# Lead of an attention block fed from three accumulator bank pairs, with its first loads and first tiles handed out differently

### What does this kernel compute?

```python
def reference(x, ctx, g_xattn, g_ffn, w_gate_up, w_down):
    x = x + tanh(g_xattn[0]) * causal_attention(layernorm(x), ctx, ctx)   # 16 heads, scale 0.25
    h = layernorm(x)
    gate, up = split(quant_dequant(h) @ quant_dequant(w_gate_up).T)      # round(v / s), s = max|v| / 127 of each row
    hq = quant_dequant(silu(gate) * up)
    return x + tanh(g_ffn[0]) * (hq @ quant_dequant(w_down).T)
```

### Which lines change?

The units of the lead are grouped (0, 1), (2), (3, 4), (5, 6), in place of (0, 1), (2, 3), (4, 5), (6), with the turns of tiles distributed anew between them and masks issued ahead; the multiplications on zeros go from 20 to 9 in the lead. The first pair of x tiles is loaded as two halves, one on each DMA queue, and the last two loads of ctx go to the other queue. ScalarE copies the first two tiles of keys into their padded places (GpSimd did), and issues the load of w_down behind these copies. Of the first two tiles of queries VectorE normalises one and GpSimd the other (VectorE did both). VectorE does the third batch's statistics before the row maxima, and paddings and the third identity move in GpSimd's order. Left out below are the names of the four semaphores that come in.

```diff
@@ -43,10 +43,10 @@
 TURNS = {
     "start": [("k", 0), ("k", 1)],
     "first": [("q", 0), ("q", 1)],
-    ("lead", 0): [("k", 2), ("q", 2)],
-    ("lead", 1): [("q2", 0), ("k", 3)],
-    ("lead", 2): [("q", 3)],
-    ("lead", 3): [("q2", 1)],
+    ("lead", 0): [("k", 2)],
+    ("lead", 1): [("q", 2)],
+    ("lead", 2): [("q2", 0), ("k", 3)],
+    ("lead", 3): [("q", 3), ("q2", 1)],
     ("slot", 0): [("k", 4)],
     ("slot", 1): [("q2", 2), ("s", 3)],
     ("slot", 2): [("q", 4), ("w", 3)],
@@ -68,7 +68,7 @@
 }
 
 
-KEEP = {"start": 8, ("lead", 0): 2, ("lead", 1): 3, ("lead", 2): 4, ("lead", 3): 3, ("slot", 16): 2}
+KEEP = {"start": 7, ("lead", 3): 2, ("slot", 16): 2}
 JOBS = [job for jobs in TURNS.values() for job in jobs]
 
 
...
@@ -250,8 +250,11 @@
 
         @block.sync
         def _(sp):
-            for b in range(B):
+            sp.dma_start(x_sb[:, 0, :], x_t[:, 0, :]).then_inc(s["x_in0"], 16)
+            for b in range(1, B):
                 sp.dma_start(x_sb[:, 2 * b:2 * b + 2, :], x_t[:, 2 * b:2 * b + 2, :]).then_inc(s[f"x_in{b}"], 16)
+                if b > 1:
+                    sp.dma_start(ctx_sb[:, 2 * b:2 * b + 2, :], ctx_t[:, 2 * b:2 * b + 2, :]).then_inc(s[f"ctx_in{b}"], 16)
             sp.dma_start(wgu_sb[:, :, :], wgu_t).then_inc(s["wgu_in"], 16)
             sp.dma_start(gates[:, 0:1], g_xattn.unsqueeze(0).to_broadcast([P, 1])).then_inc(s["gx_in"], 16)
             sp.dma_start(gates[:, 1:2], g_ffn.unsqueeze(0).to_broadcast([P, 1])).then_inc(s["gf_in"], 16)
@@ -279,7 +282,6 @@
             pool.affine_select(out=causal[:, :, :], in_=causal[:, :, :], compare_op=ALU.is_ge,
                                fill=MASKED, base=0, pattern=[[0, 4], [-1, P]],
                                channel_multiplier=1).then_inc(s["mask_made"], 1)
-            pool.tensor_scalar(ident_h[:, :], ident[:, :], 1.0, 0.0, ALU.mult, ALU.add).then_inc(s["ident_h_made"], 1)
 
             def k_padding(first, end):
                 pool.memset(k_pad[:, first:end, :, HD], 1.0).then_inc(s["k_padded"], 1)
@@ -325,19 +327,20 @@
                 pool.tensor_tensor(rstd2[:, two], rstd2[:, two], neg_half[:, :], ALU.pow).then_inc(s["rstd2_made"], 1)
 
             k_padding(0, 2)
-            k_copy(0)
-            k_copy(1)
+            k_padding(2, 4)
             rstd(0)
-            k_padding(2, T)
+            ln(1)
             k_copy(2)
             rstd(1)
             ln(2)
             k_copy(3)
+            rstd(2)
             ln(3)
+            pool.tensor_scalar(ident_h[:, :], ident[:, :], 1.0, 0.0, ALU.mult, ALU.add).then_inc(s["ident_h_made"], 1)
             pool.memset(wd_sb[:, :, I:IC * P], ROUND).then_inc(s["wd_padded"], 1)
             pool.memset(hr[:, :, I:IC * P], ROUND).then_inc(s["hr_padded"], 1)
+            k_padding(4, T)
             k_copy(4)
-            rstd(2)
             ln(4)
             k_copy(5)
             ln(5)
@@ -407,8 +410,12 @@
 
         @block.scalar
         def _(act):
-            for b in range(B):
+            act.dma_start(x_sb[:, 1, :], x_t[:, 1, :]).then_inc(s["x_in0b"], 16)
+            for b in range(2):
                 act.dma_start(ctx_sb[:, 2 * b:2 * b + 2, :], ctx_t[:, 2 * b:2 * b + 2, :]).then_inc(s[f"ctx_in{b}"], 16)
+            act.wait_ge(s["ctx_in0"], 16)
+            for n in range(2):
+                act.copy(k_pad[:, n, :, 0:HD], heads(ctx_sb[:, n])).then_inc(s["k_first"], 1)
             act.dma_start(wd_sb[:, :, 0:I], wd_t).then_inc(s["wd_in"], 16)
 
             job = [0]
@@ -571,6 +578,8 @@
             def stats(b):
                 dve.wait_ge(s[f"x_in{b}"], 16)
                 for t in range(2 * b, 2 * b + 2):
+                    if t == 1:
+                        dve.wait_ge(s["x_in0b"], 16)
                     dve.bn_stats(bn1[:, t], x_sb[:, t]).then_inc(s["stats1"], 1)
                 for t in range(2 * b, 2 * b + 2):
                     dve.wait_ge(s["stats1"], t + 1)
@@ -580,10 +589,10 @@
                 dve.tensor_scalar(rstd1[:, two], mv1[:, two, 1], LN_EPS, None, ALU.add)
                 dve.tensor_scalar(neg_mean[:, two], mv1[:, two, 0], -1.0, None, ALU.mult).then_inc(s["eps1"], 1)
 
-            def ln(n):
-                dve.wait_ge(s["rstd1_made"], n // 2 + 1)
-                dve.tensor_scalar(q_pad[:, n, :, 0:HD], heads(x_sb[:, n]), neg_mean[:, n:n + 1], rstd1[:, n:n + 1],
-                                  ALU.add, ALU.mult).then_inc(s["q_ln_made"], 1)
+            def ln_first():
+                dve.wait_ge(s["rstd1_made"], 1)
+                dve.tensor_scalar(q_pad[:, 0, :, 0:HD], heads(x_sb[:, 0]), neg_mean[:, 0:1], rstd1[:, 0:1],
+                                  ALU.add, ALU.mult).then_inc(s["q_ln_first"], 1)
 
             def w_scales(g):
                 first, end = SCALED[g]
@@ -672,13 +681,11 @@
                 scales_x(b)
 
             stats(0)
-            ln(0)
-            ln(1)
+            ln_first()
             stats(1)
+            stats(2)
             for k in range(LEAD):
                 row_max(k)
-                if k == 1:
-                    stats(2)
             post = [normalise, residual_1, centre, scale_x]
             for i in range(SLOTS):
                 row_max(LEAD + i)
@@ -800,7 +807,7 @@
                 return last
 
             def turn(step):
-                if step in KEEP:
+                if step in KEEP and step != "start":
                     keep_busy(KEEP[step])
                 for kind, n in TURNS[step]:
                     j = job[0]
@@ -812,15 +819,20 @@
                     if kind == "k":
                         if n == 0:
                             pe.wait_ge(s["ident_made"], 1)
-                        pe.wait_ge(s["k_padded"], 2 if n < 2 else 4)
-                        pe.wait_ge(s["k_ready"], n + 1)
+                        pe.wait_ge(s["k_padded"], 2 if n < 2 else 4 if n < 4 else 6)
+                        if n < 2:
+                            pe.wait_ge(s["k_first"], n + 1)
+                        else:
+                            pe.wait_ge(s["k_ready"], n - 1)
                         for c in range(4):
                             last = pe.transpose(to[:, c * P:(c + 1) * P], chunk(k_pad, n, c), ident[:, :])
                     elif kind in ("q", "q2"):
                         if kind == "q":
-                            pe.wait_ge(s["q_ln_made"], n + 1)
                             if n == 0:
+                                pe.wait_ge(s["q_ln_first"], 1)
                                 pe.wait_ge(s["q_padded"], 1)
+                            else:
+                                pe.wait_ge(s["q_ln_made"], n)
                         else:
                             pe.wait_ge(s["p1_free"], UNITS * (n // 2) + (UNITS if n % 2 else 2))
                         for c in range(4):
@@ -919,29 +931,36 @@
                                              start=False, stop=True, tile_position=(0, col), skip_group_check=True)
                 last.then_inc(s["probs_free"], 1)
 
+            def lead(*units):
+
+                for k in units:
+                    n = 2 * (k // UNITS) + P1[k % UNITS][0]
+                    pe.wait_ge(s["qT_made"], n + 1)
+                    pe.wait_ge(s["kT_made"], n + 1)
+                for r in range(4):
+                    for k in units:
+                        scores(k, r)
+
             pe.wait_ge(s["zeros_made"], 1)
-            turn("start")
+            keep_busy(KEEP["start"])
+            pe.wait_ge(s["ident_made"], 1)
             pe.wait_ge(s["mask_made"], 1)
             mask(0)
             mask(1)
+            turn("start")
+            mask(2)
             turn("first")
-            for p in range(3):
-                k = 2 * p
-                n = 2 * (k // UNITS) + P1[k % UNITS][0]
-                if p > 0:
-                    mask(k)
-                    mask(k + 1)
-                pe.wait_ge(s["qT_made"], n + 1)
-                pe.wait_ge(s["kT_made"], n + 1)
-                for r in range(4):
-                    scores(k, r)
-                    scores(k + 1, r)
-                turn(("lead", p))
+            lead(0, 1)
+            turn(("lead", 0))
+            lead(2)
+            turn(("lead", 1))
+            mask(3)
+            mask(4)
+            lead(3, 4)
+            turn(("lead", 2))
+            mask(5)
             mask(6)
-            pe.wait_ge(s["qT_made"], 3)
-            pe.wait_ge(s["kT_made"], 3)
-            for r in range(4):
-                scores(6, r)
+            lead(5, 6)
             turn(("lead", 3))
             for i in range(SLOTS):
                 k = LEAD + i
```

More of the change, by code:

```diff
@@ L212, in flamingo_gated_block @@
         ps_o3 = [ps_t[1], ps_t[0]]
-        s = {n: sem(n) for n in """x_in0 x_in1 x_in2 x_in3 ctx_in0 ctx_in1 ctx_in2 ctx_in3 gx_in gf_in wgu_in wd_in o_out0 o_out1 o_out2 o_out3
+        s = {n: sem(n) for n in """x_in0 x_in0b x_in1 x_in2 x_in3 ctx_in0 ctx_in1 ctx_in2 ctx_in3 gx_in gf_in wgu_in wd_in o_out0 o_out1 o_out2 o_out3
```

(2 more changed lines are left out.)

### What does the profiler show before the change?

One profiled execution on the slowest core, in us unless ns is written; L12 is line 12 of the kernel. 1 busy time (PEld: TensorE's weight loads), 2 busy tenths in 40 slices (PEclk: granted clock), 3 DMA queues, 4 the chain that ended last, 5 costly groups with the idle time before them and its releaser, 6 DMA issues.

```text
span 128.8 us, 3039 instructions
## 1 busy us (share of the span) xinstructions
PE 105.7 (82%) x1206; PEld 64.2 (50%) x1206; DVE 95.1 (74%) x181; ACT 75.6 (59%) x105; POOL 65.3 (51%) x97
## 2 busy tenths in 40 slices
PE   6869999799899989998998787979857567865570
PEld 2448665456577657765664463543523334433240
DVE  6497973899963559891489750499899999999942
ACT  0543312468556926856946458968705687999610
POOL 6758500178868211433111436237315994599960
PEclk9999999999999999999999999999999999999985
DMA  3999500000000000000000000000000001001132
GB/s 82 370 360 366 145 5 0 0 5 0 3 5 0 5 0 3 0 8 0 5 0 0 5 0 0 5 0 0 0 0 0 5 0 41 0 0 43 55 108 81
DMA packets 5325, 5.49 MB, mean 43 GB/s; under 512 B 576, under 2 KB 5056, under 8 KB 5312
## 3 DMA queue, kind: packets, MB, share of 16 engines
q1 hardware_dynamic: 3952, 3.54, 8.6%
q10 hardware_dynamic: 1360, 1.77, 3.9%
HBM read 4.26 MB, written 1.05 MB: 41 GB/s over the span
## 4 chain that ended last, share of the span: by engine, by line
PE 49%; DVE 25%; POOL 9%; ACT 6%; issue 5%; DMA 3%; DVEq 0%; POOLq 0%; ACTq 0%
PE psum L875 16%; DVE q_pad L611 9%; PE psum L827 5%; DVE qT L702 4%; PE psum L912 4%; POOL kT L362 4%; PE psum L862 3%; DMA ctx_sb<-in_ctx_dram 3%; PE psum L889 3%; DVE hmax L706 3%; PE psum L859 3%; DVE x L632 2%; PE psum L818 2%; PE psum L840 2%; ACT probs L457 2%
## 5 line engine op out<-in xcount | busy, mean ns | idle before, releaser
L611 DVE TENSOR_REDUCE q_pad<-psum 128x4 f32<-128x1024 f32 (+1 forms) x24 | 29.1, 1224 | 17.0 <-PE psum L875 16.8
L318 POOL TENSOR_SCALAR_AFFINE_SELECT probs<-probs 128x512 f32<-128x512 f32 (+1 forms) x24 | 18.9, 789 | 39.7 <-ACT probs L457 39.7
L457 ACT ACTIVATE probs<-psum 128x1024 f32<-128x1024 f32 x24 | 24.2, 1024 | 18.8 <-PE psum L889 11.2
L875 PE MATMUL psum<-kT,qT 17*128 17x128 f32 (+1 forms) x256 | 24.1, 341 | 1.0 <-ACT qT L437 0.8
L875 PEld LDWEIGHTS psum<-kT,qT 17*128 17x128 f32 x256 | 16.8, 185 | 7.1 <-issue 6.4
L362 POOL TENSOR_TENSOR kT<-kT,qT 128x704 f32<-128x704 f32 x7 | 11.8, 1681 | 10.7 <-ACT kT L503 10.6
L889 PE MATMUL psum<-qT,kT 17*128 17x256 f32 x128 | 16.3, 402 | 0.8 <-ACT probs L457 0.8
L437 ACT COPY qT<-psum 128x512 f32<-128x512 f32 x16 | 9.1, 586 | 11.2 <-PE psum L827 10.8
L1010 PE MATMUL psum<-w1T,xqT 128*128 128x512 bf16 (+1 forms) x48 | 10.7, 362 | 5.3 <-DVE qT L702 4.5
L702 DVE TENSOR_TENSOR qT<-psum,sw_row 128x1408 f32<-128x1408 f32 x8 | 12.9, 1614 | 0.0
L827 PE MATMUL psum<-ident,q_pad 128*128 128x128 f32 x64 | 9.6, 280 | 1.6 <-issue 0.8
(11 more groups left out here) (96 smaller groups left out, 195.7 us busy)
## 6 DMA issues: line engine op xcount, KB each, us to landing
wgu_sb<-in_L_ffn_w_gate_up_dram SPq DMA_DIRECT2D x1, 1408.0 KB, 12.2
ctx_sb<-in_ctx_dram ACTq DMA_DIRECT2D x4, 256.0 KB, 5.4
x_sb<-in_x_dram SPq DMA_DIRECT2D x4, 256.0 KB, 5.0
out_dram<-o_sb SPq DMA_DIRECT2D x8, 128.0 KB, 1.7
wd_sb<-in_L_ffn_w_down_dram ACTq DMA_DIRECT2D x1, 704.0 KB, 9.2
gates<-in_g_xattn_dram SPq DMA_DIRECT2D x1, 0.5 KB, 11.9
gates<-in_g_ffn_dram SPq DMA_DIRECT2D x1, 0.5 KB, 7.3
```

Of the source, the lines that this page charges most:

```text
L318: pool.affine_select(out=ap, in_=ap, compare_op=ALU.is_ge, fill=0.0, base=0, pattern=[[0, n_blocks], [1, P]], channel_multiplier=-1).then_ ...
L457: act.activation(probs[:, j % RING, :], p2_pair(j), ACT.Exp, scale=SCALE).then_inc(s["probs_made"], 1)
L611: dve.tensor_reduce(to, ps, AX.X, ALU.max, negate=True).then_inc(s["p1_free"], 1)
L875: last = pe.matmul(to, rows(qT, row)[:, n, c, :], keys, start=False, stop=(r == 3), skip_group_check=True)
```

### How long did it take before?

| what | before |
|---|---|
| time, median of 3 runs (range) | 130.91 us (130.84 to 131.86) |
| the profiled execution: its own time, its span | 130.65 us, 128.8 us |
| busy over the span: TensorE, VectorE, ScalarE, GpSimd | 105.7, 95.1, 75.6, 65.3 us |
| first scores of the lead start | 9.31 us |
| seventh row maximum of the lead starts, takes | 19.65 us, 1.23 us |
| mask of the first slot starts | 20.93 us |
| granted TensorE clock, 0 to 110 us and 110 to 129 us | 1.00 and 0.89 |

### What did the forecast say?

The prediction took VectorE's row maxima to set the end of the lead; 1.1 us (statistics) + 0.4 us (waits) + 0.5 us (start) gave 2.0 us at the first slot, nearly all reaching the end: 129.1 us, range 128.3 to 130.7 us.

### What happened to the run time?

Change in run time: -1.2%.

| what | before | after |
|---|---|---|
| time, median of 4 runs (range) | 130.88 us (130.13 to 131.86) | 128.99 us (128.74 to 129.34) |
| profiled execution: its own time, its span | 130.65, 128.8 us | 129.0, 127.3 us |
| first scores of the lead start | 9.31 us | 8.61 us |
| mask of the first slot starts | 20.93 us | 19.19 us |
| last row maximum of pass 1 starts | 73.22 us | 71.36 us |

After over before is 0.988, with a 95% interval of 0.9836 to 0.9924: 1.2% faster. Of the 1.74 us at the first slot's mask, 0.70 us are an earlier start and 1.04 us a shorter lead. The slots hand the gain on: the last row maximum is 1.86 us earlier.

A forecast was written before the change was run, and what follows sets the result against it.

The forecast's parts named there:

- the end is set by VectorE's row maxima: In the lead: seven maxima at some 1.2 us set the end; moving the third batch's statistics ahead gains about 1.1 us.
- Waits between the maxima: VectorE in the lead: three maxima run without a wait, two waits of about 0.3 us stay, some 0.4 us less.
- The earlier start: First scores of the lead: one tile normalised, not two, gives up to 0.96 us; after load and copy costs 0.5 us.
- Nearly all reaches the end: Slots behind the first: maxima, masks and exponentials move with it, so nearly all of the 2.0 us reaches the end.
- a lower clock with fewer zeros: TensorE in the lead: 11 fewer multiplications on zeros lower the clock, about 132.4 us; slower by over 1%: 0.09.

### Why was the prediction right, and where its reasons were wrong?

The forecast was 129.1 us (128.3 to 130.7), faster by over 1% with a chance of 0.73; measured were 128.99 us against 130.88 us, a ratio of 0.988 (0.9836 to 0.9924). The forecast gain at the first slot was 2.0 us and 1.74 us came. The total was right, but its main step was not, so the agreement is in part luck. The lead (the seven units before the first slot) became 1.04 us shorter where 1.5 us were forecast, and only because an edit without a price in the sum, the multiplications on zeros left out, had cleared the way; the start gave more than was counted.

**What made the kernel faster.** Between the groups of scores TensorE no longer does 9 multiplications on zeros, and behind that the third batch's statistics no longer interrupt VectorE. These two edits alone, put into the kernel before, moved the first slot's mask from 20.93 to 19.66 us and took the time to 129.24 us, a ratio of 0.9881 (0.9831 to 0.9931). That is 1.27 us at that mask, against 1.74 us for the whole change. With the zeros put back into the changed kernel the mask fell back from 19.19 to 20.47 us and the time from 128.99 to 130.2 us.

**The step that failed: "the end is set by VectorE's row maxima".** The prediction took the 1.14 us of statistics between two maxima to be on the path and counted 1.1 us for moving them. Moved alone, they changed the mask's start from 20.93 to 20.71 us, 0.09 us of which was an earlier start of the scores, and the time not at all (ratio 1.002, 0.9993 to 1.0047). TensorE held the path: in the chain of waits of the kernel before it stands without a break from 9.31 to 19.62 us, 2.26 us of it multiplications on zeros (0.54, 0.75 and 0.97 us) and only 0.12 us a wait for a row maximum held up by the statistics, and from 8 to 20 us it was busy for 11.77 of 12 us. The prediction named the multiplications on zeros only as a danger to the clock and put what their removal frees at nothing. It had VectorE's gaps before it (0.45 and 0.57 us, both ended by TensorE's scores), which is what an engine shows that is fed late, and read them as a small term of its own. With the zeros left out alone the lead fell from 11.62 to 10.96 us, not by 2.26 us: VectorE took over after that, and only then were the statistics worth 0.59 us. Two near-equal chains ran side by side, and each edit alone shows the slack to the other.

**Waits between the maxima: forecast 0.4 us less, measured 0.11 us more** (0.45 and 0.68 us against 0.45 and 0.57 us). The new grouping lets three maxima run on, but one mask of each of the next two pairs of units waits for a row maximum to free its banks, by some 0.15 us (four masks took 0.59 us, elsewhere 0.44 us) and by 0.32 us. With the grouping undone in the changed kernel the lead took 10.50 us against 10.58 us, with loads that landed earlier (the second pair of ctx tiles by some 0.76 us); the regrouping is not shown to matter.

**The earlier start: forecast 0.5 us, measured 0.70 us at the first scores.** The term was mis-sized: the prediction counted one tile less to normalise, half of 1.92 us. But the turn that the first scores wait for started at 8.00 us, behind VectorE's first tile alone; this tile had taken 1.52 us beside a GpSimd fill, and takes 0.41 us now. What holds the first scores now is the first keys' load, which lands at 5.20 us, 0.60 us later than before. Part of the start is handed back. The new start alone, over the old lead, moved the first scores by 0.77 us, the mask by 0.48 us and the time to a ratio of 0.9965 (0.9927 to 1.0004), because the second pair of ctx tiles lands later (at 8.96 us, where the copy behind it had started at 7.73 us before) and holds GpSimd's next tile; the chain of waits goes through this load.

**Nearly all reaches the end: right, with a little on top.** 1.74 us at the mask are 1.95 us at the first slot's row maximum. Before, the turned queries that its scores need were copied by 21.40 us, after their mask had started at 20.93 us, and the scores started at 21.67 us; now that copy ends at 19.39 us, before the mask ends. At the last row maximum of pass 1 1.86 us are left. VectorE's last addition to the output ends 2.24 us earlier (124.40 against 126.64 us), but 0.38 us of that are one group of products that took 1.21 us at a mean granted clock of 0.62 in that execution of the kernel before and 0.83 us at 1.00 now. From there to the end of the span it is 2.9 us, before 2.2 us, so the two spans differ by only 1.5 us; the median times differ by 1.89 us.

**The way to the slower side, a lower clock with fewer zeros: not there.** The granted clock is 1.00 from 8 to 20 us with 20 multiplications on zeros and with 9, and the first group of scores takes 1.17 us in both.

### What carries over to other kernels?

Before counting an interruption of one engine as a gain, look at who ends the idle time next to it and whether the chain of waits ever passes through that engine; a chain that stays on another engine says the edit is worth little by itself. Where two engines run close, price edits in the order in which the path changes hands, and expect two to be worth more together than apart (0.13 and 0.66 us of lead alone, 1.26 us together here). Filler work between dependent groups is on the path as soon as its engine is: count it first, and test whether the granted clock falls without it. Before two runs are compared, look up which load each chain goes back to: here one that landed some 0.76 us earlier nearly passed for a gain.

### What did the hardware show unexpectedly?

The same normalisation of 128 x 256 on VectorE took 1.52 us and then 0.48 us in the kernel before. Its row (shortest, median and longest in ns, first and last start), and GpSimd's fill beside it in the timeline:

```profile
L585 DVE TENSOR_SCALAR q_pad<-x_sb,neg_mean,rstd x2: 482/1001/1520, 6.4 to 7.8; 128x256 f32<-128x256 f32 x2
```

```profile
6.41 1.35 POOL L286 MEMSET k_pad<- 128x1440 f32 x1
```

The long one started at 6.38 us and ended at about 7.90 us, 0.14 us after the fill. In the changed kernel, without that fill there, it took 0.41 us, while GpSimd's normalisation that started 0.07 us behind it took 0.68 us, against 0.55 us elsewhere. In the eight kernels run, VectorE took 1.92 or 1.93 us for its two tiles in the four with the fill there, and 0.41 us for its one in the four without it. The Trainium skill's page "SBUF — State Buffer", section "SBUF: two separate sides", says that VectorE in a two-port mode and GpSimd share one pair of ports, which the one that starts first holds for its whole instruction while the other blocks. The traces agree in so far as each engine is slower beside the other (1.52 against 0.41 us; 0.68 against 0.55 us). They do not show the mode, and neither figure is that of waiting out the whole other instruction: the long normalisation ended 0.14 us after the fill, less than the 0.41 us that it takes alone. No run here moved the fill alone.

The same start code had its first scores at 8.24, 8.50, 8.54 and 8.61 us in four kernels: a spread of 0.37 us, as large as some of the steps above, which is why lengths from the first scores on are compared too. GpSimd's copy behind the second pair of ctx tiles started at 8.33, 8.81, 9.04 and 9.09 us in the same four.
